# Row-stage weights prepared in the last batch's iteration of a two-layer attention kernel

## The edit

The three row-stage weight matrices are loaded when the last batch's iteration (b = 31) starts, into the stacked query and key buffers that this batch doesn't use, and prepared step by step within that iteration (`row_weights(u)` on TensorE and VectorE, u from 7 to 23). At the start, w_qkv, the gates, the biases and w_proj have semaphores of their own, and the first rows of x are loaded from ScalarE's queue. Some constants on GpSimd are filled behind iterations -3 and -2. The second half of batch 0 is split by VectorE in place of GpSimd. The one-hot rows are written in bf16 from a bf16 ramp, four in each step u from 15 to 22 of iteration -1, and their matmuls follow one step later in the same iteration; the running count of them moves into the first three steps of iteration 0. The diff, cut to its core:

```diff
-        iota_s = sb("iota_s", [P, S])
+        iota_s = sb("iota_s", [P, S], BF16)
...
+            sp.dma_start(st_qkv, w_qkv.rearrange("(o p) c -> p o c", p=P)).then_inc(d_qkv, 16)
+            for dst, src in ((gates[:, 0:2], g_xattn.partition_broadcast(P)), (gates[:, 2:4], g_ffn.partition_broadcast(P))):
+                sp.dma_start(dst, src).then_inc(d_gate, 16)
+            sp.dma_start(cx[0:NP, 0, :], ctx_2048[0]).then_inc(d_cx[0], 16)
+            sp.dma_start(xs[:, 1, :, :], x_rows[1]).then_inc(d_x[1], 16)
             for dst, src in (
-                (gates[:, 0:2], g_xattn.partition_broadcast(P)),
...
             ):
-                sp.dma_start(dst, src).then_inc(d_w0, 16)
-            sp.dma_start(cx[0:NP, 0, :], ctx_2048[0]).then_inc(d_cx[0], 16)
-            sp.dma_start(xs[:, 1, :, :], x_rows[1]).then_inc(d_x[1], 16)
+                sp.dma_start(dst, src).then_inc(d_bias, 16)
+            sp.dma_start(st_proj, w_proj.rearrange("(o p) c -> p o c", p=P)).then_inc(d_proj, 16)
             for dst, src in (
-                (st_w1, w_int8.rearrange("(o p) c -> p o c", p=P)),
-                (st_w0, w_ternary.rearrange("(o p) c -> p o c", p=P)),
-                (st_proj, w_proj.rearrange("(o p) c -> p o c", p=P)),
-                (st_in, w_in.rearrange("(o p) c -> p o c", p=P)),
+                (lens_i[:, :], patch_lens),
...
-                (lens_i[:, :], patch_lens),
             ):
...
                 for part, steps in ((0, 1), (1, 3), (2, 4)):
-                    sp.wait_ge(s_split, U * 4 + steps)
+                    if isinstance(B, int) and B == 0 and m == 1:
+                        sp.wait_ge(s_split0, steps)
+                    else:
+                        sp.wait_ge(s_split, splits(B, m) + steps)
...
+                if isinstance(b, int) and b == NB - 1:
+                    sp.wait_ge(s_st, (NB - 1) * HS)
+                    for dst, src in ((st_in, w_in), (st_w1, w_int8), (st_w0, w_ternary)):
+                        sp.dma_start(dst, src.rearrange("(o p) c -> p o c", p=P)).then_inc(d_row, 16)
...
-            pool.memset(k6[0:KR, :, :, KEYS:KEYP], 0.0).then_inc(s_const, 1)
...
-            pool.memset(k6_ones[:, KON // 2:], ONES_PAIR).then_inc(s_const, 1)
...
-            pool.memset(v[:, :, :, :, D:VW], 0.0).then_inc(s_const, 1)
...
-            pool.memset(v[:, :, :, :, D:D + 1], 1.0).then_inc(s_const, 1)
...
+            def values_pad():
+                pool.memset(v[:, :, :, :, D:VW], 0.0).then_inc(s_const, 1)
+                pool.wait_ge(s_const, 21)
+                pool.memset(v[:, :, :, :, D:D + 1], 1.0).then_inc(s_const, 1)
...
+            def keys_pad():
+                pool.memset(k6[0:KR, :, :, KEYS:KEYP], 0.0).then_inc(s_const, 1)
+                pool.wait_ge(s_const, 23)
+                pool.wait_ge(s_xb, 4)
+                pool.memset(k6_ones[:, KON // 2:], ONES_PAIR).then_inc(s_const, 1)
...
-                if live(b + 2):
+                if live(b + 2) and live(b + 1):
                     split(b, 1, i, par, opp)
...
-            iterations(pool, body)
+            iterations(pool, body, {-3: values_pad, -2: keys_pad})
...
-            pe.wait_ge(s_const, N_EARLY)
-            pe.wait_ge(d_w0, N_W0 * 16)
+            pe.wait_ge(s_const, N_IDENT)
+            pe.wait_ge(d_qkv, 16)
...
+                pe.wait_ge(d_proj, 16)
+                for k in range(KT):
+                    for o in range(C // P):
+                        mm = pe.transpose(pv_ps[:, k * C + o * P:k * C + (o + 1) * P], st_proj[:, o, k * P:(k + 1) * P], ident[:, :])
...
+            def row_weights(u):
+
+                if u == 7:
+                    pe.wait_ge(d_row, N_ROW * 16)
+                    pe.wait_ge(s_red, NB * H * T)
+                    for bank, src in ((ms_ps[0], st_in), (ms_ps[1], st_w1)):
+                        for k in range(KT):
+                            for o in range(C // P):
+                                mm = pe.transpose(bank[:, k * C + o * P:k * C + (o + 1) * P], src[:, o, k * P:(k + 1) * P], ident[:, :])
+                        mm.then_inc(s_row_pe, 1)
...
-                                pe.wait_ge(s_set_v, 4)
+                                pe.wait_ge(s_wqkv, 1)
...
+                    if isinstance(b, int) and b == -1 and u >= HOT0 + 1:
+                        if u == HOT0 + 1:
+                            pe.wait_ge(s_wproj, 1)
+                            pe.wait_ge(s_const, N_SEL)
+                        pe.wait_ge(s_hots, (u - HOT0) * HOTS)
+                        for j in range((u - HOT0 - 1) * HOTS, (u - HOT0) * HOTS):
+                            mm = pe.matmul(pv_ps[0:NB, 0:S], sel[0:NP, NB - j:2 * NB - j], hots[0:NP, j, :],
+                                           start=(j == 0), stop=(j == NB - 1), skip_group_check=True)
+                        if u == HS - 1:
+                            mm.then_inc(s_bound, 1)
+                    if isinstance(b, int) and b == NB - 1:
+                        row_weights(u)
+
+            def padded():
+                pe.wait_ge(s_k6, 1)
+                pe.wait_ge(s_const, N_CONST)
+
+            iterations(pe, body, {-2: setup, -1: padded})
...
+                for vec, gate in ((bias_p, 0), (bias_0, 2)):
+                    dve.tensor_scalar(vec[:, :], vec[:, :], tg[:, gate:gate + 1], None, ALU.mult).then_inc(s_bias, 1)
+                dve.tensor_scalar(ginit[:, :], ginit[:, :], BCOEF, None, ALU.mult).then_inc(s_bias, 1)
...
+                f = qk[:, 1, :]
+                for name in ("q", "kcT", "k"):
+                    wait_taken(dve, -2, name)
+                dve.tensor_scalar(parts[:, 1, 0, :], f, 1.0, 0.0, ALU.mult, ALU.add).then_inc(s_split0, 1)
+                dve.wait_ge(s_split0, 1)
+                dve.tensor_tensor(f, f, parts[:, 1, 0, :], ALU.subtract).then_inc(s_split0, 1)
+                dve.wait_ge(s_split0, 2)
+                dve.tensor_scalar(parts[:, 1, 1, :], f, 1.0, 0.0, ALU.mult, ALU.add).then_inc(s_split0, 1)
+                dve.wait_ge(s_split0, 3)
+                dve.tensor_tensor(parts[:, 1, 2, :], f, parts[:, 1, 1, :], ALU.subtract).then_inc(s_split0, 1)
+
+                dve.wait_ge(s_set_pe, 2)
+                dve.tensor_copy(wprojT[:, :, :], pv_ps[:, :].rearrange("p (k c) -> p k c", c=C)).then_inc(s_wproj, 1)
                 dve.wait_ge(s_set_pe, 3)
-                dve.tensor_copy(wprojT[:, :, :], ms_ps[0][:, :].rearrange("p (k c) -> p k c", c=C)).then_inc(s_set_v, 1)
...
+                dve.tensor_copy(endsT[0:NP, :], st_ps[0][0:NP, 0:NB]).then_inc(s_ends, 1)
...
+            def boundaries(u):
+                if u == 0:
+                    dve.wait_ge(s_bound, 1)
+                    dve.tensor_scalar(steps[:, 0, :], pv_ps[0:NB, 0:S], 1.0, None, ALU.min).then_inc(s_plugs, 1)
+                if u == 1:
...
+                    dve.tensor_scalar(plugs, steps[:, 1, :], 0.0, float(NP - 1), ALU.max, ALU.min).then_inc(s_plugs, 1)
...
+            def row_weights(u):
+
+                if u == 9:
+                    dve.wait_ge(s_row_pe, 1)
+                    for k in range(KT):
+                        ins = dve.tensor_scalar(winT[:, k, :], ms_ps[0][:, k * C:(k + 1) * C], gres_c[:, k:k + 1], None, ALU.mult)
+                    ins.then_inc(s_row, 1)
+                if u == 10:
+                    dve.tensor_reduce(small[:, 0:1], st_w0, AX.XY, ALU.add, apply_absolute_value=True).then_inc(s_row, 1)
+                if u == 11:
+                    dve.wait_ge(s_row_pe, 2)
+                    dve.tensor_reduce(small[:, 2:4], w1t, AX.X, ALU.max, apply_absolute_value=True).then_inc(s_row, 1)
...
+                if u == 13:
+                    for o in range(C // P):
+                        ins = dve.tensor_scalar(st_tmp[:, o, 0:P], ident[:, :], small[:, 2 + o:3 + o], None, ALU.mult)
+                    ins.then_inc(s_row, 1)
...
+                    dve.tensor_scalar(st_gt, st_w0, small[:, 6:7], None, ALU.is_gt).then_inc(s_row, 1)
+                if u == 18:
...
+                    dve.wait_ge(s_row, 14)
+                    dve.tensor_tensor(w0b, st_gt, st_w0, ALU.subtract).then_inc(s_row, 1)
...
+                if u == HS - 1:
+                    dve.wait_ge(s_row_pe, 5)
+                    w01 = ms_ps[1][:, :].bitcast(BF16)
+                    dve.tensor_copy(w0T[:, :, :], w01[:, 0:KT * C].rearrange("p (k c) -> p k c", c=C))
+                    dve.tensor_copy(w1q[:, :, :], w01[:, KT * C:2 * KT * C].rearrange("p (k c) -> p k c", c=C)).then_inc(s_row, 1)
...
-                    if isinstance(b, int) and b == -1 and u < NB // 2:
-                        for j in range(2 * u, 2 * u + 2):
+                    if isinstance(b, int) and b == -1 and HOT0 <= u < HS - 1:
+                        for j in range((u - HOT0) * HOTS, (u - HOT0 + 1) * HOTS):
                             dve.tensor_scalar(hots[0:NP, j, :], iota_s[0:NP, :], endsT[0:NP, j:j + 1], None,
```

(192 more changed lines are left out.)

33 lines of the change are left out of this document (4 added, 29 removed).

## The program it belongs to

```python
x = x + tanh(g_xattn[0]) * attention(layernorm(x), ctx_2048, w_qkv, w_proj, b_proj)  # 16 heads, keys = 120 context + 256 own
x = x + tanh(g_ffn[0]) * ternary(layernorm(x), w_ternary, b_ternary)  # i_scale = max(|x|) over all batches; weights to -1, 0, 1
x = x + tanh(g_xattn[1]) * (rmsnorm(layernorm(x), g_res) @ w_in + b_in + depool(ctx_2048, patch_lens))
x = x + tanh(g_ffn[1]) * int8(layernorm(x), w_int8)  # rows and weight columns rounded to 127 levels
```

## The kernel as it stood

| | before |
|---|---|
| median of 3 runs | 1168.19 us |
| profiled execution, its own time | 1168.73 us |
| profiled execution, span | 1166.9 us |
| TensorE busy | 1067.9 us, 92% |
| VectorE busy | 935.4 us, 80% |
| ScalarE busy | 814.6 us, 70% |
| GpSimd busy | 697.6 us, 60% |

### One profiled run, no edit

One profiled execution on the slowest core, in us unless ns is written; L12 is line 12 of the kernel. 1 busy time (PEld: TensorE's weight loads), 2 busy tenths in 40 slices (PEclk: granted clock), 3 DMA queues, 4 the chain that ended last, 5 costly groups with the idle time before them and its releaser, 6 DMA issues.

```text
span 1166.9 us, 33482 instructions
## 1 busy us (share of the span) xinstructions
PE 1067.9 (92%) x8458; PEld 715.7 (61%) x8458; DVE 935.4 (80%) x2328; ACT 814.6 (70%) x1730; POOL 697.6 (60%) x1259
## 2 busy tenths in 40 slices
PE   4499999999999999999999999999999969988885
PEld 3256666666666666666666666666665537777673
DVE  3867788888878887888788888887878637999997
ACT  2147777777777777777777777777776737888773
POOL 4546665666655556665666666665555126777776
PEclk9789999999999999999999999999999968999997
DMA  4333433433343333334334333334333001222222
GB/s 130 86 86 102 108 105 105 105 104 105 105 105 105 106 100 98 98 98 111 101 105 104 105 106 106 105 103 107 95 97 91 23 22 35 71 87 87 87 88 90
DMA packets 158680, 110.18 MB, mean 94 GB/s; under 512 B 17154, under 2 KB 154788, under 8 KB 158628
## 3 DMA queue, kind: packets, MB, share of 16 engines
q1 hardware_dynamic: 158628, 109.56, 34.5%
HBM read 30.30 MB, written 16.29 MB: 40 GB/s over the span
## 4 chain that ended last, share of the span: by engine, by line
PE 65%; DVE 15%; issue 8%; SPq 3%; POOL 3%; DMA 3%; ACT 1%; DVEq 1%; POOLq 0%; ACTq 0%
PE pv_ps L633 15%; PE ms_ps L618 14%; PE st_ps L608 13%; PE misc L656 10%; PE misc L664 4%; DVE neg L803 3%; PE misc L659 2%; PE aux L680 2%; DVE am L1186 1%; DVE xs L1175 1%; PE misc L648 1%; PE aux L685 1%; SPq L399 1%; DMA q<-negT 1%; SPq L397 1%
## 5 line engine op out<-in xcount | busy, mean ns | idle before, releaser
L803 DVE TENSOR_REDUCE neg<-ms_ps 128x1 f32<-128x376 f32 x1024 | 526.8, 543 | 158.7 <-PE ms_ps L618 150.7
L900 ACT ACTIVATE probs<-st_ps 128x512 f32<-128x512 f32 x768 | 429.0, 598 | 33.6 <-PE st_ps L608 28.9
L618 PE MATMUL ms_ps<-k,q 96*128 96x376 bf16 x1024 | 334.6, 328 | 25.4 <-DVE neg L803 25.0
L608 PE MATMUL st_ps<-q,k 99*128 99x256 bf16 x1536 | 294.7, 273 | 4.2 <-DMA q<-negT 3.4
L608 PEld LDWEIGHTS st_ps<-q,k 99*128 99x128 bf16 x1536 | 136.6, 98 | 124.8 <-issue 39.4
L633 PE MATMUL pv_ps<-probs,v 128*32 128x256 f32 (+1 forms) x3072 | 194.1, 385 | 0.1
L656 PE MATMUL misc<-xnT,wqkvT 128*128 128x256 f32 x512 | 157.0, 391 | 2.2 <-ACT xnT L926 1.5
L618 PEld LDWEIGHTS ms_ps<-k,q 96*128 96x128 bf16 x1024 | 98.5, 96 | 96.9 <-DVE neg L803 68.4
L633 PEld LDWEIGHTS pv_ps<-probs,v 128*32 128x32 f32 (+1 forms) x3072 | 87.2, 110 | 69.8 <-issue 23.4
L479 POOL TENSOR_SCALAR negp<-neg 128x16 bf16<-128x16 f32 x64 | 13.1, 205 | 189.7 <-DVE neg L803 189.7
L656 PEld LDWEIGHTS misc<-xnT,wqkvT 128*128 128x128 f32 x512 | 93.3, 197 | 7.5 <-ACT xnT L926 2.2
(11 more groups left out here) (186 smaller groups left out, 1837.1 us busy)
## 6 DMA issues: line engine op xcount, KB each, us to landing
k<-parts SPq DMA_DIRECT2D x384, 94.0 KB, 2.7
q<-parts SPq DMA_DIRECT2D x384, 64.0 KB, 2.4
xs<-in_x SPq DMA_DIRECT2D x32, 256.0 KB, 2.7
out_dram<-xn SPq DMA_DIRECT2D x32, 256.0 KB, 2.2
cx<-in_ctx SPq DMA_DIRECT2D x32, 240.0 KB, 2.9
recurrence_input<-u_in SPq DMA_DIRECT2D x32, 120.0 KB, 2.3
plug<-plugs SPq DMA_DIRECT2D x32, 120.0 KB, 3.4
powers<-gath SPq DMA_DIRECT2D x32, 120.0 KB, 1.9
```

The costliest lines, as they stand in the source:

```text
L608: mm = pe.matmul(st_ps[u % SR][:, j * S:(j + 1) * S], k6[0:KM, r, h, k * P:(k + 1) * P], q6[0:KM, r, h, :], start=True, stop=True)
L618: pe.matmul(ms_ps[t][:, 0:KEYS], q6[0:KR, r, h % HU, t * P:(t + 1) * P], k6[0:KR, r, h % HU, 0:KEYS], start=True, stop=True).then_inc(s_ms, 1)
L803: dve.tensor_reduce(neg[:, m, t, h % HU:h % HU + 1], ms_ps[t][:, 0:KEYS], AX.X, ALU.max, negate=True).then_inc(s_red, 1)
L900: act.activation(probs[:, u % PR, :], st_ps[u % SR][:, :], ACT.Exp).then_inc(s_exp, 1)
```

## Expected

Ahead of the first batch a chain, not an engine, was taken to bound the kernel: shared-semaphore loads, split, stacking, row-weight preparation. 1168.2 - 15 (start) + 2 (end) = 1155 us, 8 in 10 between 1149 and 1162 us.

## On the chip

The edit saved 1.2% of the run time.

The changed kernel takes 1153.39 us, the median of 4 runs (1152.34 to 1156.04), against 1168.59 us for the kernel before (four runs, one more than ahead of the prediction): a ratio of 0.9877, with a 95% interval of 0.9849 to 0.9905. Its profiled execution took 1152.34 us, with a span of 1150.5 us.

What follows compares the result with a forecast made beforehand.

Steps and rivals of the forecast that it cites:

- The sign: Whole kernel: faster at 0.89, within half a per cent at 0.08, slower at 0.03.
- The start, predicted as 15 us: Ahead of batch 0 and just behind its first score: 12.5 us from an earlier first score plus 2.5 us from one-hot matmuls.
- The first matmul was to come 4 us sooner: TensorE's start: the first matmul about 4 us sooner, its load no longer waiting for the small ones.
- The bound that I named: Batch 0's first score: set by the last stacking transfer, issued near 32.5 us, plus about 2.5 us to land; near 35.5 us.
- The one-hot rows, counted at 2.5 us: Behind the first score: 3.67 us of bare matmuls go between scores, but all rows now run behind it; 2.5 us gained.
- The batches between are unchanged.: Batches between the start and the last one: no change in time claimed.
- The end, predicted as 2 us lost: Last batch: VectorE, little loaded, takes about 10 us of preparation; 2 us lost through TensorE's in-order waits.
- The way to the other side: Last batch: preparation alternating between VectorE and TensorE delays attention, paying back the 12.5 us gained; 1169 us.

## Review

### Why the prediction was right, and where its terms were off

The prediction was 1155 us and the time is 1153.4 us. The sign, the place and the mechanism were right. The main cause is the chain ahead of batch 0: its first score (the first matmul for its row maxima) came at 48.09 us and now comes at 29.11 us. Two parts of the change do that together: the single signals (w_qkv, the gates and the biases on semaphores of their own, x of batch 0 loaded from ScalarE's queue) and the row-stage preparation moved to the last batch. With only the single signals added to the kernel before, the first score comes at 41.09 us and the kernel takes 0.9945 of its time; with everything but the moved row preparation, 40.24 us and 0.992; with everything but the single signals, 40.12 us and 0.9963; with all, 29.11 us and 0.9877. So the single signals are worth 0.55% (alone) to 0.86% (last, an upper bound), and the moved preparation 0.43% beside the rest, a size that the intervals (0.9887 to 0.9952 without it, 0.9849 to 0.9905 with all) leave uncertain. The smaller parts (VectorE's split of batch 0's second half, the order of the constants) were not undone by themselves.

The total hides terms that were mis-sized. In the profiles the start gave 3.4 us more than forecast, the batches between lost 4.8 us and the end came out 4.8 us better. That the sum is within 2 us is in part luck.

- *The start, predicted as 15 us.* It is 18.4 us at iteration 0. The first matmul was to come 4 us sooner and comes 6.4 us sooner; x's layernorm, no longer behind the wait for all six loads and the scaling of the biases, gives another 1.5 us; and the eight key-projection matmuls behind it take 1.99 us in place of 3.78 us. That last gain is most likely the clock: the 1.99 us stand beside a granted clock of 1.00, the trace has no clock record for the 3.78 us, and in a kernel in which the record says 0.50 the same matmuls took 3.71 us. The kernel before, TensorE:

```profile
...
23.96 3.78 PE L656 MATMUL misc<-xnT,wqkvT 128*128 128x256 f32 x8 [0.69 <-ACT qk L943]
...
```

The bound that I named, the last stacking transfer and about 2.5 us to land, is the one that holds: issued at 26.55 us, scores at 29.11 us.
- *The one-hot rows, counted at 2.5 us.* They are worth about 1 us. With this part alone undone, the stretch from first score to iteration 0 is 26.2 us, against 25.2 us; the kernel's time was the same, 1153.33 us, with an interval of 0.7%, in which 1 us doesn't show. The 3.67 us of bare matmuls are gone, but the rows now run behind the first score, and TensorE waits 3.9 us for them.
- *"The batches between are unchanged."* This step failed. The program of the batches is the same, but 4.8 us of the lead go there: 3.3 us from iteration 0 to the first update (VectorE's residual update of batch 0) and 1.7 us from update 24 to update 29, with 0.2 us regained between. In iteration 0 TensorE waits 2.02 us for a small transfer of row maxima, `q<-negT` (0.73 us before). It stands in SyncE's queue behind twelve stacking transfers, which start 16.1 us behind the start of iteration 0 (14.7 us before). Right behind that wait 24 matmuls took 2.79 us in place of 1.50 us, at a mean granted clock of 0.57 over those 4 us. The changed kernel's profile needs 50.2 us for this early stretch and the kernel before 46.9 us. Two kernels that add to the changed one nothing but three or eight 32-byte transfers at the start show no such drop of the clock, wait 1.1 us and need 47.6 and 47.7 us. So, as far as one profile of each tells, about 0.8 of the 3.3 us are the change's and the rest is this one execution's. The timeline of the changed kernel:

```profile
...
81.27 0.39 PE L651 MATMUL st_ps<-q,k 99*128 99x256 bf16 x2 [2.02 <-DMA q<-negT]
...
82.66 2.79 PE L676 MATMUL pv_ps<-probs,v 128*32 128x256 f32 x24
...
```

its windows view (busy times of PE, PEld, DVE, ACT and POOL, then the granted clock, the share of DMA and GB/s):

```profile
82.00:86.00 4.00, 4.00 (x34) 1.85 (x33) 1.52 (x4) 1.95 (x4) 0.00 (x0) 0.57 0.37 92
...
```

and the kernel before at the same place:

```profile
...
98.28 0.39 PE L608 MATMUL st_ps<-q,k 99*128 99x256 bf16 x2 [0.73 <-DMA q<-negT]
...
99.58 1.50 PE L633 MATMUL pv_ps<-probs,v 128*32 128x256 f32 x24
...
```

For the late stretch, update 24 to 29, the five profiled kernels that prepare the row weights in the last batch take 137.1 to 137.5 us, with 1.4 to 2.0 us of waits for `q<-negT`; the three that prepare them at the start take 135.8 to 136.2 us, with 0.4 us of such waits or none. Stalled issues on SyncE's queue come ahead of the waits, each beside a 16 KB packet on an instruction queue. Three or eight more issues on that queue did not move them. What differs is where the packets fall: in the five kernels one falls 22.5 to 22.7 us behind update 24, on a stacking transfer; in the three it falls 18.5 to 18.9 us behind it, on a small transfer, `recurrence_input`. In the changed kernel TensorE runs 257 instructions in the mean from one packet to the next (the last section has the count), and the moved preparation shifts TensorE's program. That this shift moves the packets, and with them the stalls, is argued from these counts; no run shifts TensorE's program alone.

- *The end, predicted as 2 us lost.* The preparation, 8.4 us of VectorE's time in the last batch, costs nothing there that shows: from update 29 to the row stage, four of the five kernels that do it there take 36.6 us (one 38.1 us), and the three others 36.9, 37.0 and 38.7 us. The 2.8 us that the changed kernel gains from update 29 to the end are chance as far as the runs show: with the single signals alone, preparation still at the start, that stretch is 246.5 us, shorter than the changed kernel's 248.4 us (251.2 us before).

The way to the other side, 13 us of preparation as bare in the last batch as at the start, did not come about: the last batch has room for it on VectorE, whose busy share in the slice where that batch ends rose from 3 to 5 tenths.

### What to carry to other kernels

Time saved ahead of the first iteration of a pipelined loop counts almost in full as far as the loop's entry (19.0 us at the first score, 18.4 us at the entry); a wait for several loads under one semaphore costs the last of them, so give the load that starts the chain its own. Price such a lead where the loop has settled, not at the loop's entry: here 18.4 us at the entry were 15.3 us at update 24 and 13.6 us at update 29, as TensorE waited for transfers that stood late in SyncE's queue, and in one stretch ran at a lower clock. Preparation that only a later stage needs cost nothing that showed in the last iteration, where VectorE had room; but moving it probably shifted where the program's instruction packets fall in the batches ahead, at a cost of about 1.3 us.

### What the hardware showed that I had not expected

In the changed kernel SyncE's issue of one transfer, usually 0.6 us for a stacking transfer, takes 0.3 to 1.3 us longer about every 14 us in the batches that stand as straight-line code, and not once between 250 and 735 us, in the looped batches. The stalled issues at 787.19, 801.04, 815.13, 830.82 and 846.64 us have transfers on queue q8 that begin at 787.16, 800.89, 815.08, 830.78 and 846.38 us; the DMA view shows none of them from 200 to 760 us. They are 16 KB each (0.38 MB in 23 packets). The Trainium skill's page "Advanced Engine Details and Errata", section "ISA Cache", gives a line of 16 KB, 256 instructions; the size of the q8 packets agrees. The count of instructions points at TensorE's code: from 772.7 to 992.2 us TensorE runs 190 to 312 recorded instructions (weight loads, matmuls and semaphore instructions) between one q8 packet and the next, 257 in the mean, and in the eight kernels the means of the same stretch are 251 to 262; each other engine runs 16 to 47 in the mean. No run shows why a packet for one engine should hold up SyncE's issue.

Four one-hot rows on VectorE take 0.86 us in some steps and up to 2.55 us in others, and the long ones lie beside GpSimd's long instructions, above all `tensor_tensor`. The Trainium skill's page "SBUF — State Buffer", section "Terms", says that the two engines share a pair of ports that one of them holds for a whole instruction; the changed kernel's trace agrees: a row takes 0.27 us alone, and the row begun at 40.00 us takes 1.00 us and ends 0.08 us behind the `tensor_tensor` that GpSimd began at 39.54 us. Its timeline, VectorE and GpSimd:

```profile
...
40.00 2.55 DVE L967 TENSOR_SCALAR xs<-iota_s,endsT 120x256 bf16<-120x256 bf16 x4
43.39 0.86 DVE L967 TENSOR_SCALAR xs<-iota_s,endsT 120x256 bf16<-120x256 bf16 x4
...
39.54 1.38 POOL L536 TENSOR_TENSOR parts<-qk,parts 128x632 bf16<-128x632 f32 x1 [0.18 <-POOL parts L534]
40.88 1.40 POOL L575 TENSOR_TENSOR xs<-xs,bias_p 128x256 f32<-128x256 f32 x2
43.66 0.26 POOL L513 TENSOR_SCALAR negp<-neg 128x16 bf16<-128x16 f32 x1 [1.39 <-DVE neg L897]
...
```

The first four rows shown run beside two instructions of GpSimd; the next four while it mostly waits.
